# Order of GpSimd's adds, and of the loads of combined weights, in a two-phase adapter kernel

### Which function is being tuned?

```python
w = weight[adapter_ids]                      # (128, 1024, 1024), 16 experts
y = einsum('bsi,boi->bso', x, w)             # x: (128, 64, 1024)
h = einsum('bsd,nrd->nbsr', y, lora_A)       # 8 LoRAs of rank 16
lora_out = einsum('nbsr,nor->bso', h, lora_B * coef)
out = x + einsum('bsd,od->bso', y, W) + bias + lora_out
```

### What does the change do?

GpSimd's adds of a pair now wait until VectorE has made all seven remainders of the next pair, and the bias adds of the next pair are laid between them; VectorE makes the seven remainders in a row behind the take of A12. The order of the products becomes A11, A12, S2, S4, S1, S3, A22, and in the first two pairs the four that need no T1, T3 or T4 come first for both. The three sums T1, T3 and T4 are loaded side by side with one transfer for the high and one for the low parts, the low one from ScalarE's queue. Pieces of `weff` are asked for earlier, into a buffer apart from their sums, and their turning, rounding and splitting move to earlier slots of the loop.

```diff
-    T1, T2, T3, T4 = range(4)
-    A11, A12, S2, S1, S3, S4, A22 = range(7)
+    T2, T1, T3, T4 = range(4)
+    A11, A12, S2, S4, S1, S3, A22 = range(7)
...
-        piece_raw = nc.alloc_sbuf_tensor_at("piece_raw", [P, 2, SEG], f32, offset=piece_at)
+        piece_raw = nc.alloc_sbuf_tensor_at("piece_raw", [P, 2, SEG], f32, offset=piece_at + 3 * BLOCK_BYTES)
...
+        def beside(held, other):
+            return held[:, bass.ds(other, 1), 0:PIECES * THREE // (KT * P), :, :].rearrange("p a c t m -> p (a c t m)").rearrange(
+                "p (g f) -> p g f", f=THREE)
+
+        def done_at(p, i):
+            if isinstance(p, int) and p < 2:
+                return ((1, 2, 3, 4, 9, 10, 11), (5, 6, 7, 8, 12, 13, 14))[p][i]
+            return p * OPS + (i + 1)
...
             sp.wait_ge(tile_done, SLOTS)
-            for i in (T1, T3, T4):
-                for comb, held in ((comb_hi, w_hi), (comb_lo, w_lo)):
-                    at = T_AT[i] // P
-                    load_comb(i, held[:, bass.ds(other, 1), at // KT:at // KT + 2, :, :].rearrange("p a c t m -> p (a c t) m"),
-                              comb[:, :, i * P:(i + 1) * P].rearrange("g p f -> p g f"))
+            sp.dma_start(beside(w_hi, other).bitcast(f32), comb_hi[:, :, P:HALF].rearrange("g p f -> p g f")).then_inc(other_combs, 16)
...
+            pool.nop().then_inc(piece_free, 1)
             for b in range(RING):
                 load_x(2 * RING + b, b)
-            load_piece(0)
+                if b == 0:
+                    load_piece(0)
             with pool.Fori(3, SLOTS // RING) as g:
-                for b in range(RING):
-                    load_x(RING * g + b, b)
+                load_x(RING * g, 0)
+                load_x(RING * g + 1, 1)
+                pool.wait_ge(piece_turned, g * 2 - 4)
+                load_piece(pool.snap(g - 2))
+                load_x(RING * g + 2, 2)
                 store_piece(pool.snap(g - 3))
+                load_x(RING * g + 3, 3)
                 pool.wait_ge(piece_stored, g * 32 - 64)
-                load_piece(pool.snap(g - 2))
+                pool.nop().then_inc(piece_free, 1)
...
-            def add_first(p, q):
-                pool.wait_ge(rest_biased, p * 2 + 2)
+            def out_step(p, q, loads=None):
+                if loads is not None:
+                    pool.wait_ge(op_ready, p * OPS + 2 * OPS)
                 pool.wait_ge(common_copied, p + 1)
-                add_rows(p, q, 0, 0, 0)
-                pool.wait_ge(taken, p * TAKES + 2)
-                add_rows(p, q, 1, 0, 1)
-
-            def add_second(p, q):
-                pool.wait_ge(taken, p * TAKES + 5)
-                for half in (1, 0):
-                    add_rows(p, q, 2, 1, half)
+                pool.wait_ge(taken, p * TAKES + 1)
+                add_rows(q, 0, 0, 0)
+                if loads is not None:
+                    add_bias(1 - q, 0, loads)
+                pool.wait_ge(taken, p * TAKES + 4)
+                add_rows(q, 1, 0, 1)
+                if loads is not None:
+                    add_bias(1 - q, 1)
+                pool.wait_ge(taken, p * TAKES + 6)
+                add_rows(q, 2, 1, 0)
+                add_rows(q, 2, 1, 1)
...
+            act.wait_ge(piece_free, PIECES + 1)
+            act.dma_start(beside(w_lo, other).bitcast(f32), comb_lo[:, :, P:HALF].rearrange("g p f -> p g f")).then_inc(other_combs, 16)
...
             def piece_step(i, u):
-                if u == 1:
+                if u == 0:
                     turn_piece(i)
-                elif u == 3:
+                elif u == 1:
                     split_piece(i)
...
-                take(p, q, A12, 0, 0, 1)
-                split(A11, A12)
+                dve.wait_ge(rest_biased, p * 2 + 2)
+                take(p, q, A12, 0, 0)
+                split(*range(OPS))
                 take_common(p, q, S2, 0)
-                split(S2, S1)
-                dve.wait_ge(rest_biased, p * 2 + 2)
-                take(p, q, S1, 0, 1, 2)
+                take(p, q, S4, 0, 1)
+                take(p, q, S1, 0, 1, 0, 3)
                 take(p, q, S1, 1, 1)
-                split(S3)
                 take_common(p, q, S3, 1)
-                split(S4, A22)
-                take(p, q, S4, 0, 1, 0, 3)
-                take(p, q, A22, 1, 0, 4)
+                take(p, q, A22, 1, 0, 3)
...
-                        if i in (S2, S1, S3, A22):
-                            comb = {S2: T2, S1: T1, S3: T3, A22: T4}[i]
-                            pe.wait_ge(comb_loaded[comb], 128 if comb == T2 else 32)
+                        if i == S2:
+                            pe.wait_ge(first_comb, 16 * CHUNKS)
+                        elif i == S1:
+                            pe.wait_ge(other_combs, 32)
...
-            pair_products(0, 0)
-            pair_products(1, 1)
+            for ops in (range(S1), range(S1, OPS)):
+                for p in range(2):
+                    pair_products(p, p, ops)
```

More of the change, by code:

```diff
@@ L234, in grouped_adaln_ffn_kernel @@
         piece_stored = sem("piece_stored")
-        comb_loaded = [sem(f"comb_loaded{i}") for i in range(4)]
+        piece_free = sem("piece_free")
+        first_comb = sem("first_comb")
+        other_combs = sem("other_combs")
         y_turned = sem("y_turned")
@@ L246, in grouped_adaln_ffn_kernel @@
         route_steps = []
-        T_AT = {T1: 0, T3: 2 * D, T4: 4 * D}
+        THREE = 3 * P
+        def beside(held, other):
[5 more added lines that the diff above has]
+            return p * OPS + (i + 1)
         FOLD_BANK = [3, 0, 1, 2, 3, 1, 2, 3]
@@ L328, in load_rest @@
                                  x[bass.ds(samples[s], 1)].rearrange("a (j m) n -> (a j) m n", m=2)).then_inc(rest_loaded[q], 16)
-            def load_comb(i, dst, src):
-                sp.dma_start(dst.bitcast(f32), src).then_inc(comb_loaded[i], 16)
             def load_next_expert(slot):
@@ L378, in _ @@
             sp.wait_ge(w_ready, ranks * CHUNKS + CHUNKS)
-            sp.wait_ge(piece_stored, 32 * PIECES)
+            sp.wait_ge(piece_free, PIECES + 1)
             for comb, held in ((comb_hi, w_hi), (comb_lo, w_lo)):
                 for c in range(CHUNKS // 2):
-                    load_comb(T2, held[:, bass.ds(par, 1), CHUNKS // 2 + c, 0:KH, :].rearrange("p a t m -> p (a t) m"),
-                              comb[c * 4:(c + 1) * 4, :, T2 * P:(T2 + 1) * P].rearrange("g p f -> p g f"))
+                    sp.dma_start(held[:, bass.ds(par, 1), CHUNKS // 2 + c, 0:KH, :].rearrange("p a t m -> p (a t) m").bitcast(f32),
+                                 comb[c * 4:(c + 1) * 4, :, T2 * P:(T2 + 1) * P].rearrange("g p f -> p g f")).then_inc(first_comb, 16)
             load_rest(0, 0)
@@ L482, in _ @@
                 store_piece(pool.snap(g - 3))
+                load_x(RING * g + 3, 3)
                 pool.wait_ge(piece_stored, g * 32 - 64)
-                load_piece(pool.snap(g - 2))
+                pool.nop().then_inc(piece_free, 1)
             store_piece(PIECES - 1)
+            pool.wait_ge(piece_stored, 32 * PIECES)
+            pool.nop().then_inc(piece_free, 1)
             pool.wait_ge(bias_loaded, 16)
[L488 to L492, removed]
@@ L494, in add_rows, with add_bias @@
-            def add_rows(p, q, i, m, half):
+            def add_bias(q, m, loads=None):
+                if loads is not None:
+                    pool.wait_ge(rest_loaded[q], loads)
+                nc.gpsimd.tensor_tensor(out_rows[q][:, m, :], out_rows[q][:, m, :], bias_sb[:, :], ALU.add).then_inc(rest_biased, 1)
+            def add_rows(q, i, m, half):
                 rows = out_rows[q][:, m, half * HALF:(half + 1) * HALF]
                 nc.gpsimd.tensor_tensor(rows, rows, common[q][i][:, :], ALU.add).then_inc(common_added, 1)
-            def add_first(p, q):
-                pool.wait_ge(rest_biased, p * 2 + 2)
+            def out_step(p, q, loads=None):
+                if loads is not None:
+                    pool.wait_ge(op_ready, p * OPS + 2 * OPS)
@@ L501, in add_first @@
                 pool.wait_ge(common_copied, p + 1)
-                add_rows(p, q, 0, 0, 0)
-                pool.wait_ge(taken, p * TAKES + 2)
-                add_rows(p, q, 1, 0, 1)
-            def add_second(p, q):
-                pool.wait_ge(taken, p * TAKES + 5)
-                for half in (1, 0):
-                    add_rows(p, q, 2, 1, half)
[L512 to L515, removed]
-            with pool.Fori(0, PAIRS // 2 - 1) as g:
[L517 to L522, removed]
@@ L523, in _ @@
-            add_first(PAIRS - 1, 1)
-            add_second(PAIRS - 1, 1)
+                pool.wait_ge(taken, p * TAKES + 1)
[4 more added lines that the diff above has]
+                add_rows(q, 1, 0, 1)
+                if loads is not None:
+                    add_bias(1 - q, 1)
+                pool.wait_ge(taken, p * TAKES + 6)
+                add_rows(q, 2, 1, 0)
@@ L526, in _ @@
+                add_rows(q, 2, 1, 1)
```

(44 more changed lines are left out.)

### What does the profiler show before the change?

One profiled execution on the slowest core, in us unless ns is written; L12 is line 12 of the kernel. 1 busy time (PEld: TensorE's weight loads), 2 busy tenths in 40 slices (PEclk: granted clock), 3 DMA queues, 4 the chain that ended last, 5 costly groups with the idle time before them and its releaser, 6 DMA issues.

```text
span 1631.4 us, 33034 instructions
## 1 busy us (share of the span) xinstructions
PE 1442.6 (88%) x5882; PEld 1132.7 (69%) x5883; DVE 1187.6 (73%) x1580; ACT 480.6 (29%) x681; POOL 733.9 (45%) x875
## 2 busy tenths in 40 slices
PE   8999899998979997967994989899888889988886
PEld 5887677787758885855873867677667667766664
DVE  8865776666778666468863688778877877897775
ACT  5343443333444334234430112211221121122211
POOL 4365343543444453535201454455445544554554
PEclk9999899999989998988997999999999899999898
DMA  8876765656667565467749545544555555555454
GB/s 270 271 221 191 212 189 162 208 174 195 201 192 235 151 198 191 148 191 236 218 150 269 133 127 143 145 125 123 144 137 128 132 144 136 125 128 144 127 129 100
DMA packets 185582, 279.01 MB, mean 171 GB/s; under 512 B 33344, under 2 KB 153664, under 8 KB 177344
## 3 DMA queue, kind: packets, MB, share of 16 engines
q1 hardware_dynamic: 141328, 146.88, 34.7%
q10 hardware_dynamic: 19184, 73.41, 14.5%
q0 software_dynamic: 25024, 58.24, 12.0%
HBM read 194.51 MB, written 83.89 MB: 171 GB/s over the span
## 4 chain that ended last, share of the span: by engine, by line
issue 32%; DVE 18%; SPq 16%; DMA 13%; POOL 9%; ACT 3%; DVEq 2%; POOLq 2%; ACTq 2%; PE 0%
SPq L317 10%; DVE w_lo L806 6%; DMA out_dram<-rows_by 4%; POOL rows_by L491 4%; DMA comb_lo<-piece_lo 4%; POOL rows_by L496 3%; DVE rows_by L741 3%; SPq L258 3%; ACT w_hi L540 2%; DMA x_raws<-y_scr 2%; DVE x_turn L837 2%; DVE block L952 2%; DMA piece_raw<-weff 2%; POOL x_raws L270 2%; SPq L327 2%
## 5 line engine op out<-in xcount | busy, mean ns | idle before, releaser
L270 POOL DMA_DIRECT2D x_raws<-in_x_dram x560 | 299.2, 534 | 339.3 <-issue 161.7
L496 POOL TENSOR_TENSOR rows_by<-rows_by,common 128x512 f32<-128x512 f32 x128 | 199.7, 1570 | 331.2 <-DVE common L988 187.0
L1199 PE MATMUL ps<-w_hi,op_hi 128*128 x896 | 261.5, 416 | 61.4 <-ACT op_hi L675 39.1
L1083 PE MATMUL ps<-w_hi,x_both 128*128 (+1 forms) x976 | 260.4, 410 | 55.4 <-ACT x_both L548 16.3
L969 DVE TENSOR_TENSOR op_lo<-block,op_hi 128x512 fp32r<-128x512 f32 x224 | 293.8, 1347 | 3.6 <-ACT op_hi L675 3.6
L1204 PE MATMUL ps<-w_hi,op_lo 128*128 x896 | 256.3, 409 | 33.7 <-DVE op_lo L969 33.7
L1083 PEld LDWEIGHTS ps<-w_hi,x_both 128*128 128x128 f32 x976 | 190.3, 196 | 107.3 <-issue 60.1
L1201 PE MATMUL ps<-w_lo,op_hi 128*128 x896 | 258.0, 411 | 0.0
L1199 PEld LDWEIGHTS ps<-w_hi,op_hi 128*128 128x128 f32 x896 | 174.5, 197 | 112.4 <-issue 71.6
L1087 PE MATMUL ps<-w_hi,x_both 128*128 (+1 forms) x976 | 248.4, 396 | 0.0
L1090 PE MATMUL ps<-w_lo,x_both 128*128 (+1 forms) x976 | 247.5, 395 | 0.0
(11 more groups left out here) (123 smaller groups left out, 943.3 us busy)
## 6 DMA issues: line engine op xcount, KB each, us to landing
w_place<-in_L_cond_weight_dram SPq DMA_DIRECT2D x480, 128.0 KB, 4.0
y_scr<-rows_by ACTq DMA_DIRECT2D x72, 512.0 KB, 4.6
x_raws<-in_x_dram POOLq DMA_DIRECT2D x560, 64.0 KB, 3.3
x_raws<-y_scr SPq DMA_DIRECT2D x512, 64.0 KB, 2.3
rows_by<-in_x_dram SPq DMA_DIRECT2D x128, 256.0 KB, 4.5
out_dram<-rows_by ACTq DMA_DIRECT2D x128, 256.0 KB, 4.1
weff<-fold_sb POOLq DMA_DIRECT2D x8, 512.0 KB, 11.5
piece_raw<-weff POOLq DMA_DIRECT2D x64, 64.0 KB, 2.3
```

The lines of the kernel that those rows point to most:

```text
L270: eng.dma_start(x_raw[b][BLK * q:BLK * (q + 1), 2 * h:2 * h + 2, :], rows[:, :, q * SEG:(q + 1) * SEG]).then_inc(loaded, 16)
L496: nc.gpsimd.tensor_tensor(rows, rows, common[q][i][:, :], ALU.add).then_inc(common_added, 1)
L1083: mm(ps[b][:, cols], x_hi[b][:, t, :], hi[t], start=t == 0, stop=False)
L1199: mm(bank[i], op_hi[q][i][:, t, :], hi[t], start=t == 0, stop=False)
```

### How fast was the old version?

| | |
|---|---|
| median of 3 runs | 1631.93 us (1629.86 to 1632.0) |
| profiled execution, its own time | 1633.21 us |
| its span | 1631.4 us |
| busy: PE / DVE / ACT / POOL | 1442.6 / 1187.6 / 480.6 / 733.9 us |
| remainders, L969 (VectorE, 128x512) | 224, mean 1347 ns |
| half-row adds, L496 (GpSimd, 128x512) | 128, mean 1570 ns |
| bias adds, L491 (GpSimd, 128x1024) | 64, mean 2699 ns |
| takes, L979 (VectorE, reads PSUM) | 160, mean 681 ns |
| between 1200 and 1600 us: PE / DVE busy | 359.95 / 328.21 of 400 us |

### What was predicted before the run?

The prediction took the second phase to be bounded by a loop through two pairs, not by TensorE. It summed 1632 - 22 (steady pairs) - 8 (change of phase) - 5 (first phase) = 1597 us, range 1575 to 1622.

### What happened to the run time?

New time over old: 0.9588, so faster.

The changed kernel takes 1563.32 us (median of 4 runs, 1560.40 to 1566.14) beside 1630.89 us for the kernel before in the same session: a ratio of 0.9588, 95% interval 0.9564 to 0.9613. It is 67.6 us faster.

The account below looks back on a forecast made before the run.

Parts of the forecast that it names:

- 22 us for the steady pairs: Second phase: two pairs take 45.2 us instead of 46.7, or 0.75 per pair, some 22 us less over 29 pairs.
- 8 us for the change of phase: Change of phase: TensorE's idle times of 8.54 and 11.5 us shrink; 8 us taken off.
- 5 us for the pieces of weights in the first phase: First phase: pieces arrive earlier and GpSimd's queue no longer stands for a piece's store; perhaps 5 us saved.
- GpSimd's queue: First phase: it no longer stands still for the store of a piece; part of the perhaps 5 us.
- one loop of two pairs, 46.7 us: Second phase: time between SyncE's requests for residual rows, 1335.97 to 1382.71; forecast to fall to 45.2 us.
- 12.0 us for GpSimd's adds: Second-phase loop: first add to end of last, 1363.57 to 1375.56; forecast 9.8 us without VectorE beside, and no 0.7 take after.
- 1.4 was forecast: Second-phase loop: GpSimd's first add starts about 1.4 us later, as five more remainders (3.10 us) go ahead of it.
- eight early products: Change of phase: eight products needing no sums of weights come first; part of the 8 us taken off.
- The way to the other side: Second phase: adds still run beside VectorE's work, staying 12 us; loop 48 us, time about 1646 us; slower given 0.08.

### Why was the prediction wrong?

The direction was right (1597 us forecast, faster); the time is 1563.3 us, 34 us below the forecast and outside the range of 1575 to 1622. The three terms of the sum were all mis-sized: 22 us for the steady pairs, which gave none (3.7 us longer), 8 us for the change of phase, which gave 1.3, and 5 us for the pieces of weights in the first phase, which gave 69.3.

**The main cause is the piece part.** With the piece part alone (pieces of `weff` loaded early into a buffer of their own, stored earlier, and turned, rounded and split in earlier slots) the kernel took 1561.8 us; with everything but the piece part it took 1629.8 us, where the kernel before took 1629.0 us beside both. Before, VectorE came to each piece of `weff` in the order of its program and stood there until it had landed, 127.2 us in 13 waits, up to 18.2 us at once. A piece was asked for only behind four x loads and behind the landing of the last piece's store. The x tiles and expert weights that TensorE needed stood in VectorE's program behind it. The Trainium skill, page PSUM — Partial Sum Buffer, section Engine vs sequencer instructions, says that the queues of ScalarE, VectorE and GpSimd are strictly first in, first out. The trace agrees: VectorE stood up to 18.2 us for a piece which the first phase doesn't use, and did not go on to the x tiles behind it.

Five kernels set VectorE's stand for pieces (load or buffer, read from the profile) beside the median time:

| pieces | VectorE's stand, us | time, us |
|---|---|---|
| as before | 127.2 | 1628.8 to 1630.9, by session |
| early load, early steps, late store | 113.8 | 1617.7 |
| early load alone | 61.8 | 1572.6 |
| whole change | 48.0 | 1563.3 |
| whole piece part, second phase as before | 47.1 | 1561.8 |

From 127.2 to 47.1 the stand falls by 80.1 us and the time by 67.2 (from 1629.0 in the same session): 0.84 us for each. The prediction had named GpSimd's queue, which stood 69.2 us for the landing of its stores. That standing is still there, 58 us of it, in the kernel with the early load alone, which has 56 us of the gain, and in the one with early load, early steps and late store, which has 11.

TensorE shows the same loss in two parts. From 100 us to the second phase it was idle 70.5 us before (749.0 less 678.5) and 15.4 us after (679.7 less 664.3), so 55 us less. The other 14 us are in its busy time, for the same 2832 or 2833 matmuls: after idle stretches of 7.5 to 12 us eight matmuls took 3.4 to 3.8 us in place of 2.0, most of them at the lower of its two clock levels (1.2 in place of 2.4 GHz), and the granted clock of the stretch was 0.96 before and 0.99 after.

```profile
625.03 3.41 PE L1083 MATMUL ps<-w_hi,x_both 128*128 x8 [12.17 <-ACT rows_by L574]
757.91 3.52 PE L1083 MATMUL ps<-w_hi,x_both 128*128 x8 [12.11 <-ACT x_both L548]
```

These two rows are of the kernel before. **The step that failed is the term for the first phase, "perhaps 5 us" for pieces that arrive earlier and a queue of GpSimd that does not stand; it measured 69.3 us.** It did not size the term by TensorE's idle time in that stretch, nor by VectorE's stand. The releasers of TensorE's waits shown here are ScalarE's, and ScalarE waited for VectorE:

```profile
ACT x_both L548 <- DVE x_turn L837: 184.2, 62, 18.1
```

In the changed kernel ScalarE stands 73.8 us for turned x and 53.8 us for the sums of pieces, which it now rounds ahead of x. The piece is two hops away from TensorE, and only VectorE's own waits name it.

**Steady pairs: the loop was right, two of its terms were not.** The prediction took one loop of two pairs, 46.7 us, and put 12.0 us for GpSimd's adds down to slowing beside VectorE, with 9.8 us left when alone. In one of the two loops of the changed kernel the adds do take 9.7 us (1348.82 to 1358.52), but they took 10.7 there before. In the loop that the prediction had read they went only from 12.0 to 11.5 us. Of those 12.0 us, 2.19 were this:

```profile
1367.42 5.20 POOL L491 TENSOR_TENSOR rows_by<-rows_by,bias_sb 128x1024 f32<-128x1024 f32 x2 [2.19 <-DMA rows_by<-in_x_dram]
```

a wait for residual rows and no slowing, and it is there afterwards too, with 1.73 us. The two loops, one for even and one for odd pairs, hold each other by these rows, and each has to be read. In mean of both:

| part of the loop | before, us | after, us |
|---|---|---|
| residual rows asked for, to the transposes of y | 20.2 | 20.1 |
| to GpSimd's first add behind them | 8.3 | 10.3 |
| to the end of its adds | 11.3 | 10.6 |
| to the next residual rows | 7.1 | 6.3 |
| two pairs | 47.0 | 47.3 |

The first add comes 2.0 us later where 1.4 was forecast: 1.4 in the loop that was read, 2.6 in the other, where no block sum had been slowed. The adds give 0.7 where 2.2 was forecast, and the end gives 0.8. So the term of 22 us measured 3.7 us the other way. The largest part, 20 us, is mostly sixteen loads of y issued one behind another on one queue (13.4 us), which nothing in the change touched.

**The mechanism of the adds was right.** A remainder took 682 ns in mean with GpSimd still and 1347 ns before. With the wait for the remainders taken away the kernel took 1588.0 us, 25 us more. The Trainium skill, page SBUF — State Buffer, section Who interferes with whom, says that an instruction of VectorE with two inputs in SBUF contends with one of GpSimd that reads SBUF, while one with at most one SBUF input, outside the modes that use two ports, does not. The trace agrees, as the remainders and block sums were slowed and the takes, which read PSUM and one SBUF tensor, averaged 681 ns before and 685 after. But the change also put all seven remainders ahead of the adds, and by the table the later start takes back what the undisturbed work gives; that is read from the loops, and no run had the one without the other. Of VectorE's time 164 us were freed, much of it while the loads of y were still being issued, where VectorE waits anyway.

**Change of phase: one wait for another.** The prediction took 8 us off here, for eight early products "that need none" of the sums and for fewer transfers. The wait of 8.5 us for the later sums did go; one of 2.9 us for a remainder is left. But the early products need T2 from the third of them on (S2), so only two stand ahead of the wait for T2. And the low parts of the sums, asked for on ScalarE's queue at 782.0 us, went ahead of the sum T2 that TensorE needs first, and its wait for T2 rose from 11.5 to 18.6 us. With that transfer behind the high parts on SyncE's queue the wait fell to 10.2 us, but the residual rows of the second pair came later (GpSimd waited 11.6 us for them, in place of 2.9), and the kernel still took 1563.5 us. T2 and those rows move in a stretch in which DMA is 0.82 busy; that they compete for it is an inference.

**The way to the other side** that the prediction named, adds that still run beside VectorE's work, did not occur. Its price was also summed wrongly: 48 us for two pairs in place of 46.7 is 0.65 us per pair, 19 us over 29 pairs and about 1651 us, not 0.5 and 1646.

### What carries over to other kernels?

Work that a phase does for a later phase can stop it if it sits in the program order of an engine that feeds the bottleneck. Ask for its inputs, and free its buffers, well before that engine gets to it, and move load, store and consumer together: an early consumer in front of a late store lost 56 us against the whole part. Size such a term by the idle time of the bottleneck engine in that stretch (here 70 us), and follow that engine's releasers back until a wait names a cause outside the chain.

Before counting time freed on two engines as gained, write out the whole loop, for both parities where buffers alternate, and tell slowing from waiting in each part.

### What did the runs show of the hardware?

A block sum or remainder of 128x512 fp32 on VectorE takes 0.69 us by itself and 0.61 us in a row of seven, with GpSimd still; beside GpSimd's adds seven took 7.56 us in place of 4.29, and two took 5.06. GpSimd's add of 128x512 takes 1.27 us alone and 1.67 beside them, that of 128x1024 2.39 and 2.6 to 2.85. The last of the sixteen loads of y landed 4.3 us after its issue when a store of 1 MB was issued at the same time, and 2.2 us after it otherwise.
